# Attention stage of a fused Mamba, attention and mixture-of-experts kernel: k laid out by DMA, v's bias moved past the softmax, some work moved between engines

### What is the reference?

```python
x1 = x + layernorm(mamba(layernorm(x)))
n  = layernorm(x1)                         # rows regrouped: attention goes over the 8 sequences at each position
qkv = n @ Wqkv.T + bqkv                    # 128 -> 384, 4 heads of 32
att = softmax(q @ k.T / sqrt(32))          # 8 x 8 for each position and head
y  = layernorm(n + (att @ v) @ Wo.T + bo) * g1 + be1
e  = argmax(y @ Wg.T)                      # one of 8 experts for each row
z  = layernorm(y + relu(y @ W1[e] + b1[e]) @ W2[e] + b2[e]) * g2 + be2
out = x1 + layernorm(z)
```

### What does the change do?

k of a group is copied once from PSUM by ScalarE, into a new tile `kT` of all 128 partitions, and four DMAs, issued by SP, place the four heads in `kz`; `scores` waits for these DMAs. v is copied by ScalarE in one instruction over both banks, where VectorE added v's bias in two; the bias goes through Wo and is added to the row of `bo`, once, ahead of the stage. The sums over two PSUM banks (`logits_of_x`, `residual`, `logits_of_o`) are one instruction each where they were two, and `residual` stands ahead of `logits_of_x` on VectorE. Of the four norm tiles of a group GpSimd keeps two, and ScalarE takes two. The first two groups' k, made in Mamba's last step, is still copied head by head. Renumbered rows and counts of semaphores are left out here.

```diff
@@ sync
+        def place_k(j):
+            sp.wait_ge(S["k_copied"], k_copies(j + 1))
+            sp.sem_inc(carrier, 1)
+            sp.wait_ge(S["scores"], j - 1)
+            sp.sem_inc(carrier, 1)
+            for h in range(HEADS):
+                r = slice(h * HD, (h + 1) * HD)
+                sp.dma_start(kz[r, j % 2, :, h, :], kT[r, :].rearrange("p (w k) -> p w k", w=GT))\
+                  .then_inc(S["k_placed"], 16)
...
             for j in later(s, -13, 4):
                 load_x(j)
+            for j in later(s, -2, 2):
+                place_k(j)
             for j in later(s, 0, 1):
                 store_v(j)
@@ tensor
         def scores(j):
...
-            pe.wait_ge(S["k_copied"], HEADS * (j + 1))
+            if j < 2:
+                pe.wait_ge(S["k_copied"], k_copies(j + 1))
+            else:
+                pe.wait_ge(S["k_placed"], 16 * HEADS * (j - 1))
...
+        def project_value_bias():
+            pe.wait_ge(S["gap_chain"], 6)
+            pe.matmul(a2[:, P:P + WIDE], w["bqkv"][:, 2:3].broadcast_to([P, P]), w["wo"][:, :], start=True, stop=True)\
+              .then_inc(S["weights_summed"], 1)
@@ scalar
+        def b_norm(j):
+            act.wait_ge(S["b_rstd"], roots(j + 1))
...
+            for i in range(POOL_TILES, GT):
+                a = act.activation(xn[:, j % 2, i, :], xg[:, j % 2, i, :], ACT.Identity,
+                                   bias=shift[:, i:i + 1], scale=rstd[:, i:i + 1])
+            a.then_inc(S["b_normed"], 1)
...
         def copy_k(j):
             act.wait_ge(S["k_projected"], j + 1)
-            for h in range(HEADS):
-                r = slice(h * HD, (h + 1) * HD)
-                act.activation(kz[r, j % 2, :, h, :], a1[r, :].rearrange("p (w k) -> p w k", w=GT),
-                               ACT.Identity, bias=w["bqk"][r, 1:2]).then_inc(S["k_copied"], 1)
+            if j >= 3:
+                act.wait_ge(S["k_placed"], 16 * HEADS * (j - 2))
+            act.activation(kT[:, :], a1[:, :], ACT.Identity, bias=w["bqkv"][:, 1:2]).then_inc(S["k_copied"], 1)
...
+        def copy_v(j):
+            act.wait_ge(S["v_projected"], j + 1)
+            if j >= 2:
+                act.wait_ge(S["v_stored"], 16 * (j - 1))
+            act.activation(vs[:, j % 2, :, :].rearrange("p (h i) d -> p h i d", h=2), wide(v_pair)[:, :, :, 0:D], ACT.Copy)\
+               .then_inc(S["v_copied"], 1)
@@ vector
-        def copy_v(j):
...
         def logits_of_x(j):
...
+            else:
+                dve.wait_ge(S["v_copied"], j + 1)
...
-            for h in range(2):
-                i = dve.tensor_tensor(lx[:, j % DEEP, 2 * h:2 * h + 2, :], wide(v_pair)[:, h, :, D:],
-                                      consts_l[:, 0:1, :].broadcast_to([P, 2, EXPERTS]), ALU.add)
-            i.then_inc(S["lx_ready"], 1)
+            dve.tensor_tensor(lx[:, j % DEEP, :, :].rearrange("p (h i) e -> p h i e", h=2), wide(v_pair)[:, :, :, D:],
+                              consts_l[:, 0:1, :].unsqueeze(1).broadcast_to([P, 2, 2, EXPERTS]), ALU.add)\
+               .then_inc(S["lx_ready"], 1)
...
+        def add_value_bias():
+            dve.wait_ge(S["gap_chain"], 6)
+            dve.wait_ge(S["weights_summed"], EARLY_FOLDS + 3)
+            dve.tensor_tensor(w["rows"][:, 0, :], w["rows"][:, 0, :], a2[:, P:P + D], ALU.add)\
...
+            for j in due(s, 11):
+                residual(j)
             for j in later(s, -1, 1):
-                copy_v(j)
                 logits_of_x(j)
             for j in due(s, 11):
-                residual(j)
                 logits_of_o(j)
@@ gpsimd
-            for i in range(GT):
+            for i in range(POOL_TILES):
                 a = pool.tensor_scalar(xn[:, j % 2, i, :], xg[:, j % 2, i, :], rstd[:, i:i + 1], shift[:, i:i + 1],
                                        ALU.mult, ALU.add)
-            a.then_inc(S["b_normed"], 1)
+            a.then_inc(S["xn_by_pool"], 1)
```

More of the change, by code:

```diff
@@ L825, in copy_k @@
                     act.activation(kz[r, :, h, :], m1[r, :].rearrange("p (w k) -> p w k", w=TT),
-                                   ACT.Identity, bias=w["bqk"][r, 1:2]).then_inc(S["k_copied"], 1)
+                                   ACT.Identity, bias=w["bqkv"][r, 1:2]).then_inc(S["k_copied"], 1)
             def copy_second_q():
@@ L831, in copy_second_q @@
                 act.wait_ge(s_dbc, STEPS - 1)
-                act.activation(front["qT"][:, HALF:2 * HALF], m1[:, :], ACT.Identity, bias=w["bqk"][:, 0:1])\
+                act.activation(front["qT"][:, HALF:2 * HALF], m1[:, :], ACT.Identity, bias=w["bqkv"][:, 0:1])\
                    .then_inc(S["q_copied"], 1)
@@ L852, in ahead @@
                     act.wait_ge(s_dbc, STEPS - 1)
-                    act.activation(front["qT"][:, 0:HALF], m1[:, :], ACT.Identity, bias=w["bqk"][:, 0:1])\
+                    act.activation(front["qT"][:, 0:HALF], m1[:, :], ACT.Identity, bias=w["bqkv"][:, 0:1])\
                        .then_inc(S["q_copied"], 1)
@@ L1040, in v_ahead @@
                 dve.wait_ge(s_bx, PE_MADE * (STEPS - 1))
[L1041 to L1044, removed]
+                dve.tensor_copy(front["vs"][:, 0:HALF], m1[:, :]).then_inc(S["v_copied"], 1)
             def ahead(n):
@@ L1285, in attention @@
     DEEP = 4
+    POOL_TILES = 2
     mask_l, mask_r = front["mask_l"], front["mask_r"]
@@ L1295, in attention @@
     qT = front["qT"].rearrange("p (a q) -> p a q", a=2)
+    kT = sb("kT", [P, GT * P])
     halves = arena[:, :].rearrange("p (a x) -> p a x", a=4)
@@ L1312, in attention @@
     rstd1 = sb("b_rstd1", [P, GT])
-    eps1 = sb("b_eps", [P, 1])
+    eps1 = w["eps"] = sb("b_eps", [P, 1])
     shift1 = sb("b_shift1", [P, GT])
@@ L1367, in roots, with k_copies @@
         return 2 * min(groups, 2) + 3 * max(groups - 2, 0)
+    def k_copies(groups):
+        return HEADS * min(groups, 2) + max(groups - 2, 0)
     def wide(pair):
@@ L1380, in load_x @@
                 sp.wait_ge(S["b_normed"], j - 1)
+                sp.sem_inc(carrier, 1)
+            if j >= 4:
+                sp.wait_ge(S["xn_by_pool"], j - 3)
                 sp.sem_inc(carrier, 1)
@@ L1455, in turn_x @@
             pe.wait_ge(S["b_normed"], j + 1)
+            if j >= 2:
+                pe.wait_ge(S["xn_by_pool"], j - 1)
             if j >= 1:
@@ L1466, in project_qk @@
                 pe.wait_ge(S["lx_ready"], j)
+                pe.wait_ge(S["v_copied"], j)
             pe.matmul(a1[:, :], w["wqk"][:, D:2 * D], xT[:, :], start=True, stop=True).then_inc(S["k_projected"], 1)
         def project_v(j):
-            pe.wait_ge(S["k_copied"], HEADS * (j + 1))
+            pe.wait_ge(S["k_copied"], k_copies(j + 1))
             pe.wait_ge(S["lx_ready"], j)
+            if j >= 2:
+                pe.wait_ge(S["v_copied"], j)
             for i in range(GT):
@@ L1603, in slot @@
                 fold_gate(s + 5)
+            if s == -3:
+                project_value_bias()
             for j in due(s, 0):
@@ L1633, in scalar @@
     def scalar(act):
+        def b_norm(j):
+            act.wait_ge(S["b_rstd"], roots(j + 1))
+            if j >= 2:
+                act.wait_ge(S["b_transposed"], j - 1)
+                act.wait_ge(S["xb_ready"], j - 1)
+            for i in range(POOL_TILES, GT):
+                a = act.activation(xn[:, j % 2, i, :], xg[:, j % 2, i, :], ACT.Identity,
+                                   bias=shift[:, i:i + 1], scale=rstd[:, i:i + 1])
+            a.then_inc(S["b_normed"], 1)
         def root(out, var, s_out, before):
@@ L1642, in b_root @@
             act.wait_ge(S["b_normed"], j)
+            if j >= 3:
+                act.wait_ge(S["xn_by_pool"], j - 2)
             root(rstd, mv[:, :, 1], S["b_rstd"], roots(j))
@@ L1670, in copy_q @@
                 act.wait_ge(S["scores"], j - 1)
-            act.activation(qT[:, j % 2, :], a0[:, :], ACT.Identity, bias=w["bqk"][:, 0:1]).then_inc(S["q_copied"], 1)
+            act.activation(qT[:, j % 2, :], a0[:, :], ACT.Identity, bias=w["bqkv"][:, 0:1]).then_inc(S["q_copied"], 1)
         def copy_k(j):
             act.wait_ge(S["k_projected"], j + 1)
-            for h in range(HEADS):
-                r = slice(h * HD, (h + 1) * HD)
-                act.activation(kz[r, j % 2, :, h, :], a1[r, :].rearrange("p (w k) -> p w k", w=GT),
-                               ACT.Identity, bias=w["bqk"][r, 1:2]).then_inc(S["k_copied"], 1)
+            if j >= 3:
+                act.wait_ge(S["k_placed"], 16 * HEADS * (j - 2))
+            act.activation(kT[:, :], a1[:, :], ACT.Identity, bias=w["bqkv"][:, 1:2]).then_inc(S["k_copied"], 1)
         def exponent(j):
@@ L1700, in copy_oT @@
                .then_inc(S["oT_copied"], 1)
+        def copy_v(j):
+            act.wait_ge(S["v_projected"], j + 1)
+            if j >= 2:
+                act.wait_ge(S["v_stored"], 16 * (j - 1))
+            act.activation(vs[:, j % 2, :, :].rearrange("p (h i) d -> p h i d", h=2), wide(v_pair)[:, :, :, 0:D], ACT.Copy)\
```

(84 more changed lines are left out.)

10 lines of the change are left out of this document (removed).

### What does the profiler show before the change?

The page is one execution under the profiler, slowest core; times in us unless marked ns, Lnnn a source line. Parts: engine busy times, 40 slices in busy tenths (PEclk is TensorE's granted clock), DMA queues, the critical chain, the costliest instruction groups (busy, mean ns, idle before and its releaser), DMA issues. The chain is left out here.

```text
span 1159.5 us, 25745 instructions
## 1 busy us (share of the span) xinstructions
PE 1050.0 (91%) x8362; PEld 881.7 (76%) x8362; DVE 1044.8 (90%) x1993; ACT 973.5 (84%) x2044; POOL 932.9 (80%) x710
## 2 busy tenths in 40 slices
PE   7699999899999999999999999978888888889991
PEld 3488887788878888788888887857566666889991
DVE  6999999899999999999999999998579988688884
ACT  3989999999999999999999999996478875566672
POOL 2499999899999999999899998988437875486665
PEclk9899999999999999999999999999999998999996
DMA  7634333342333433334333333342476656787650
GB/s 199 197 110 120 98 120 98 109 127 93 121 95 120 126 101 120 102 110 124 105 117 114 98 107 99 111 142 72 117 182 161 168 146 179 257 244 247 224 197 27
DMA packets 151746, 156.57 MB, mean 135 GB/s; under 512 B 47136, under 2 KB 97058, under 8 KB 151614
## 3 DMA queue, kind: packets, MB, share of 16 engines
q1 hardware_dynamic: 146270, 142.31, 41.9%
q0 software_dynamic: 5344, 12.63, 3.2%
HBM read 111.42 MB, written 23.20 MB: 116 GB/s over the span
## 5 line engine op out<-in xcount | busy, mean ns | idle before, releaser
L1169 POOL TENSOR_TENSOR cm<-rows_or_blocks 128x1024 f32<-128x1024 f32 x256 | 604.0, 2370 | 75.5 <-DVE rows_or_blocks L982 73.7
L982 DVE TENSOR_TENSOR_SCAN rows_or_blocks<-abuf,hstate,bank_pair 128x512 f32<-128x512 f32 x512 | 611.8, 1259 | 15.2 <-PE bank_pair L511 6.1
L534 PE MATMUL bank_pair<-ident,cm 128*128 128x128 f32 x2048 | 252.6, 273 | 1.2 <-POOL cm L1169 1.2
L534 PEld LDWEIGHTS bank_pair<-ident,cm 128*128 128x128 f32 x2048 | 229.6, 140 | 10.6 <-issue 8.5
L778 ACT ACTIVATE abuf<-delta,aneg 128x512 f32<-128x512 f32 x256 | 166.5, 714 | 4.1 <-DVE rows_or_blocks L982 4.1
L778 ACT ACTIVATE abuf<-xg_or_delta,aneg 128x512 f32<-128x512 f32 x256 | 166.6, 713 | 3.8 <-DVE rows_or_blocks L982 2.9
L514 PE MATMUL bank_pair<-ident,ub 128*128 128x128 f32 x1024 | 135.2, 274 | 13.7 <-ACT ub L789 6.9
L514 PEld LDWEIGHTS bank_pair<-ident,ub 128*128 128x128 f32 x1024 | 116.8, 141 | 32.4 <-issue 21.8
L429 PE MATMUL bank_pair<-xnT,rows_or_blocks 128*128 128x512 f32 x256 | 124.5, 602 | 4.4 <-DVE xnT L955 2.4
L789 ACT ACTIVATE ub<-vs_or_uT,bT 128x256 f32<-128x256 f32 x256 | 108.6, 497 | 0.2
L789 ACT ACTIVATE ub<-uT,bT 128x256 f32<-128x256 f32 x256 | 108.6, 498 | 0.1
(11 more groups left out here) (297 smaller groups left out, 1933.1 us busy)
## 6 DMA issues: line engine op xcount, KB each, us to landing
rows_or_blocks<-c_rows SPq DMA_DIRECT2D x256, 256.0 KB, 3.2
w_of_tile<-w SPq DMA_DIRECT2D x71, 256.0 KB
rows_or_blocks<-routed SPq DMA_DIRECT2D x71, 128.5 KB
xT_and_rstd<-in_xt SPq DMA_DIRECT2D x16, 257.5 KB, 3.7
xres<-in_x SPq DMA_DIRECT2D x16, 256.0 KB, 4.2
x_rows<-x1t SPq DMA_DIRECT2D x16, 256.0 KB, 3.7
xg_or_delta<-x_rows SPq DMA_DIRECT2D x16, 256.0 KB
v_rows<-vs_or_uT SPq DMA_DIRECT2D x16, 256.0 KB, 2.6
```

Of the source, the lines that this page charges most:

```text
L534: mm = pe.matmul(ps_y[j // 2][:, (j % 2 * CH + c) * P:(j % 2 * CH + c + 1) * P], cm[:, n % CM_RING, c, j * P:(j + 1) * P], ident[:, :], is ...
L982: dve.tensor_tensor_scan(hbuf[:, n % RING, c, :], abuf[:, n % RING, c, :], ps_bx[n % 2 * CH + c][:, :], hstate[:, bass.ds(g * (NST * CH) + ...
L1169: pool.tensor_tensor(cm[:, n % CM_RING, :, :], hbuf[:, n % RING, :, :], c, ALU.mult).then_inc(s_cm, 1)
```

### How long did it take before?

| what | value |
|---|---|
| median of 3 runs | 1161.85 us (1160.84 to 1164.2) |
| the profiled execution's own time | 1161.68 us |
| its span in the profile | 1159.5 us |
| DVE busy, whole span | 1044.8 us (90%) |
| PE busy | 1050.0 us (91%) |
| ACT busy | 973.5 us (84%) |
| POOL busy | 932.9 us (80%) |
| first and last start of `scores` (L1484) | 826.7 and 968.2 us |
| from one `scores` to the next in mid-stage (899.10 to 908.50 us) | 9.40 us |
| busy in the 20 us from 880 us: PE, DVE, ACT, POOL | 17.41, 18.03, 16.96, 16.32 us |
| DMA share in the same stretch, granted PE clock | 0.70, 1.00 |

### What was expected?

It took SP's issues (about 9.0 us) and k's own loop (8.2, or over 9) to bound a group at 9.05 us. About 14 of 16 groups gain 0.35 us, 5 us in all: 1157 us, range 1149 to 1166.

### Faster or slower?

The edit cost 1.4% of the run time.

| | before | after |
|---|---|---|
| median | 1162.76 us (10 runs, 1160.84 to 1168.43) | 1179.37 us (10 runs, 1175.78 to 1184.26) |
| ratio of after to before | | 1.0138, 95% interval 1.0112 to 1.0164 |
| span of the profiled execution | 1159.5 us | 1174.7 us |
| `scores` of groups 1, 3, 4, 5, 16 start at | 827.06, 841.65, 850.95, 861.56, 968.48 us | 828.98, 845.30, 860.67, 871.08, 982.80 us |
| mean of the last eleven groups (fifth to sixteenth `scores`) | 9.72 us | 10.16 us |

The change makes the kernel slower by 16.6 us. The ten runs after fall into two bunches, five of 1175.78 to 1177.97 us and five of 1180.76 to 1184.26, so the median lies between them, and the profiled execution (1176.4 us) is one of the shorter.

The account below looks back on a forecast made before the run.

Parts of the forecast that it names:

- the loop through k's copies: Mid-stage, `scores` through four head copies and VectorE's sums to the next `scores`: 9.40 us a group, falling to about 6.5.
- The sync engine's sum of 9.0 us a group: SP's serial DMA issues in a group: about 6.5 us before plus 2.5 for the four DMAs placing k.
- k's own loop of 8.2 us: From `scores` through k's copy (3.9 us), three issues (1.85) and last landing (2.4) to next `scores`; over 9 if landing slows.
- The landing of 2.4 us: Last DMA placing k, before the next `scores`: lands in 2.4 us if it is like the store of v.
- The way to the other side that the prediction named: Placed k lands 4 us after issue, each group takes 9.9 us, time 1169 us; slower by over 0.3% given 0.20.
- ScalarE's room: ScalarE's work in each group of the stage stays near 7.8 us.
- the bias product: Ahead of the stage, v's bias through Wo: costs about half a microsecond, once.

### Why was the prediction wrong?

The main cause: k now reaches TensorE through four DMAs in each group, in series with the scores. Their issues fill the sync engine's queue, k's own turn in it comes late, behind the load of v, and `scores` waits for the landing of the last. With the four DMAs left out (`scores` then reads a k that is not placed) the kernel took 1152.08 us, with them 1179.37; the k part alone, put on the kernel before, took 1176.34 against 1162.84 for the kernel before beside it.

- **TensorE binds once the loop through k's copies is gone: borne out, but only without the DMAs.** The prediction had a loop through four copies of k that sets 9.40 us a group and falls to about 6.5 us, so that other things bind, TensorE with about 8.2 us of work among them. With the DMAs left out a group took 8.64 us, and TensorE was busy for 19.16 of 20 us. What the loop itself fell to is not shown.
- **The sync engine's sum of 9.0 us a group: too small, and this step failed.** The prediction added four issues (2.5 us) to the 6.5 us from the store of v to the end of the load of x. The queue takes 10.13 us a group (five groups, 870.47 to 921.12 us), and the mean of a group in the late stage is 10.16 us, slower than the 9.72 of before. The four issues cost 2.6 us, near the forecast; what grew is the time between the issues. Of the 6.5 us before, 6.04 were issues (0.38 + 2.46 + 2.68 + 0.52) and 0.43 gaps; in the five groups after, the issues sum to 8.72 us a group and the gaps to 1.41: the waits for the store of v to land and for k's copy, and the steps of the queue. Some issues also stretch, as one load of x from 0.55 to 1.68 us.
- **k's own loop of 8.2 us: too small, and this step failed too, most by a wait that was put at nothing.** From one `scores` to the next the prediction added 3.9 us until k is copied, 1.85 for three issues and 2.4 for the last landing, as if the sync engine were free when k is ready. In the last six groups whose `scores` waited for the placed k the means are 4.1 us, then 1.4 us in which k stands behind the load of v in the queue (0.7 to 2.0), 2.1 for three issues and 2.9 for the landing, 10.5 us in all. In the group whose `scores` start at 901.74 us: 4.17 + 0.71 + 1.99 + 3.88 = 10.75 us from the `scores` at 890.99.
- **The landing of 2.4 us, taken from the store of v: about right in most groups.** From the start of the fourth issue to the scores that waited for it, it was 2.1 to 2.7 us in seven of the nine groups that waited, and 3.9 in two.
- **The way to the other side that the prediction named came only in part.** It had k landing 4 us after its issue, 9.9 us a group and 1169 us, and gave 0.20 to a slower kernel. k was late, but mostly by its place in the queue: the landing took 3.9 us in two groups alone. The 6.1 us lost at the fourth group, where the load of v behind the load of the second expert weights took 7.51 us to issue and k stood behind it, were not in it.
- **TensorE's slower clock was in no sum.** From 862 to 952 us the granted clock was 0.90 where it had been 1.00, by estimate about 9 us of TensorE's time, near the 10.1 us of waiting for k itself. It counts on the path: from 901.74 to the next `scores` at 911.31 us TensorE ran without a wait and still took 9.57 us.
- **The issue is a cost of its own.** With one DMA for the same 256 KB (the layout by heads left out) the kernel took 1165.02 us: three issues fewer are worth 14.4 us of the 27.3 us that lie between the kernel with the four DMAs and the one without, by the queue behind them and by an earlier start of k's own transfer, which this run does not tell apart. The Trainium skill, page "DMA: Bandwidth & Descriptors", section "Rules for kernel authors", says to coalesce small transfers, since under 64 KB one pays mostly overhead; the pieces here are 64 KB, and this pair of times agrees.
- **Another queue does not help.** With the four DMAs issued by ScalarE the kernel took 1184.93 us: k then came in time from the fifth group on, but the issues held ScalarE for 2.57 us a group, and TensorE waited for ScalarE's exponent. The same section says that spreading DMAs over issuing engines does not add bandwidth and saves only the sequencer's issue time; here SP's issue time was saved and ScalarE paid it, which was dearer (1184.93 against 1179.37 us).
- **ScalarE's room was judged rightly for the whole change, but the parts depend on each other.** The prediction had it near 7.8 us of work a group; it was busy for 60.28 of 90 us, about 6.8 a group, and did not bind. With the head copies put back and all else of the change kept the kernel took 1170.8 us, as ScalarE was then busy for 18.35 of 20 us.

What stays open: why the landing took 3.9 us in two groups and 2.1 to 2.7 in the others (the DMA share rose from 0.64 to 0.69), and whether k would come in time if it were issued ahead of the load of v, which was not tried. The first `scores` starts 1.9 us later; 0.8 us are there at the loads ahead of the stage, whose start varies by as much and more between the profiles (823.96 to 825.74 us). From these loads to the first `scores` it is 3.05 us in the kernel before and 4.0 to 4.6 in every other kernel, 4.64 with the k part alone, which has no bias product. So the bias product, put at half a microsecond, is not needed for that loss; the product's own cost no run shows.

### What carries over to other kernels?

A copy that an engine makes in 2 us is not made free by a DMA: add up the queue's issues with its gaps and waits, and put the wait for a turn in the queue and the landing, as measured under the stage's own traffic, into the loop that the data stands in. An idle share of an issuing queue is room for transfers nobody waits for soon, not for four that the next matmul needs. Work moved to an engine must be judged with all that stays on it: with v's copy and two norm tiles moved to ScalarE the kernel took 1152.08 us when one copy of k and no placing stood beside them, and 1170.8, more than the 1162.84 of before, when ScalarE kept all four copies.

### What did the runs show of the hardware that was not expected?

Waits of TensorE for the placed k are also followed by slower matmuls. The 32 score matmuls took 1.93 us after the wait of 6.11 us, 1.94 after 2.23 and 1.08 after 0.30; the granted clock from 862 to 952 us was 0.90 with the placing, 1.00 before, and 1.00 with the DMAs left out. 1.93 against 1.08 is near the ratio of the two levels, 1.2 and 2.4 GHz. A wait of 2.22 us in another group was followed by scores at 1.08 us and then by q's projection at 1.60 in place of 1.12 us, so the fall can come somewhat after the wait. The Trainium skill, page "TensorE: Matmul & The Clock Gate", section "What's actually happening", says that the throttled state is the default and activity releases it; these rows agree.

The issue of one of the DMAs that place k held its engine for about 0.65 us whether it carried 64 KB (2.59 us for four on the sync engine, 2.57 on ScalarE) or 256 KB (0.64 us for one). The store of v and the load of x, also 256 KB each, mostly held the sync engine for 0.38 to 0.55 us, so the bytes alone do not set it.
